# Blocks of an expert layer taken in pairs instead of fours, with two input buffers instead of four

## The chip, the cores and the metric

The kernel runs on one core of a Trainium2 chip. The metric is the time of one execution on the device, in microseconds. Five engines work side by side: TensorE (matrix products and transposes), VectorE, ScalarE, GpSimd and SyncE. Each follows its own instruction stream in order and waits on semaphores for the others. SyncE only issues DMAs. GpSimd also issues DMAs, among them the indirect ones that scatter and gather rows.

## What is computed

Eight sequences of 256 tokens of width 512 pass through a layer with two halves. The first is a cross attention in which each token keeps the 54 largest scores of 256. The second is an expert layer: a router takes 6 of 16 experts for each token, each expert is a gated network of inner width 352, and a shared network of twice that width is applied to every token.

```python
scores = softmax(x @ gate_w.T)
topk_w, topk_ids = top_k(scores, 6)
topk_w = topk_w / (topk_w.sum(-1, keepdims=True) + 1e-20)
combine = einsum('tk,tke->te', topk_w, one_hot(topk_ids, 16))

def body(acc, ew):
    w13_e, w2_e, c_e = ew
    return acc + c_e[:, None] * swiglu(x, w13_e, w2_e), None   # silu(x@g.T) * (x@u.T) @ w2.T
out, _ = scan(body, zeros, (w13, w2, combine.T))
out = out + swiglu(x, sw13, sw2)
```

## The kernel before

**Stages.** The attention, the router and one half of the shared network run batch by batch in the first 300 us. While this goes on, GpSimd scatters each normalised token to six places of `sorted_dram`, one region of rows for each expert. The rest of the kernel is a row of *blocks*. A block is 128 tokens that go through one set of weights (one expert, or one half of the shared network). Blocks 0 to 7 (`FIRST` = 8) are shared ones. From block 8 on come the routed blocks, which read `sorted_dram` and write their result to `y_dram`; then 16 shared blocks, beside which GpSimd gathers six rows of y for each token and VectorE adds them with their weights.

**How many routed blocks.** There is room for 112. How many there are depends on the router: each expert needs its tokens divided by 128, rounded up. VectorE counts them, rounds the sum up to a multiple of `UNROLL` and writes it to `used_end`. All engines loop over groups of `UNROLL` blocks: 96 blocks always (`FIRST_ROUTED` to `FIRST_SPARE`), the groups of the last 16 only if `used` lies behind them (lines 569 to 571 for SyncE, and the same on the others). A block over the real number works on zeros. Zero blocks are stored behind each expert's rows (lines 528 to 530) and, for the rounding, `UNROLL - 1` more behind the last expert (lines 534, 535).

**One block on TensorE** (`group`, from `block_transpose` in line 739). In iteration n it transposes the tokens of block n+1 (line 748), transposes the hidden values of block n-1 (line 770), runs gate and up of block n (line 760, 24 matmuls) and the down projection of block n-1 (line 783, 9 matmuls). ScalarE and VectorE split each transposed tile into a high and a low part (lines 934, 1152). VectorE copies the result of a routed block out of PSUM into `ys` (`take_y`, line 1459), two buffers.

**Input and output.** `xb` holds the token tiles on their way in, `UNROLL` buffers. SyncE loads them: `load_block` (line 504) from `xn2_dram`, `load_sorted` (line 542) from `sorted_dram`. Either waits for `bx_mm`, which counts transposed blocks, to reach n - UNROLL + 1, so that the buffer is free. `store_y` (line 547) waits for `y_taken` and stores `ys`. In the loop SyncE's order is fixed:

```python
def load_and_store(g):
    for j in range(UNROLL):
        n = g * UNROLL + j
        load_sorted(n, j)
        store_y(n - UNROLL, j)
```

**Weights.** Three slots hold weight sets. When the last block of an expert is through its down projection, GpSimd casts the next set from `raw` into the free slot (line 1774, then the low part in line 1776) and issues the DMAs of the set after it (lines 1758 and 1761).

Of the kernel before, what the change touches and what calls it, by code (L numbers as in the profile page):

```python
# [28 lines left out]
I32 = mybir.dt.int32  # L29
# [4 lines left out]
P = 128  # L34
# [3 lines left out]
TILES = TOKENS // P  # L38
TPB = SEQ // P
KC = D // P  # L40
NC = SEQ // P
EXPERTS, TOPK = 16, 6
# [4 lines left out]
INSIDE = 4  # L47
FIRST = TILES - INSIDE * TPB
# [4 lines left out]
SLOT = 2 * WSET  # L53
HALF_A = WSET - 2 * INNER - HC * D
SLOTS = 3
UNROLL = 4
FIRST_ROUTED = FIRST // UNROLL
FIRST_SPARE = (FIRST + ROUTED - EXPERTS) // UNROLL
END_ROUTED = (FIRST + ROUTED) // UNROLL
READY = 3  # L60
# [2 lines left out]
XN2S = 3  # L63
LAST_USES = BATCH // XN2S
RING = 12
EPS = 1e-5
SCALE = float(D) ** -0.5
ROUNDS = -(-KEEP // 8)
# [37 lines left out]
def xattn_moe(nc, x, ctx_n, ctx_t, wq_t, wo_t, beta_q, beta_k, gate, log_tau, gate_w_t,  # L106
              w13, w2, sw13, sw2, out):
    with ExitStack() as stack:
        def sb(name, shape, dt=F32):
            return stack.enter_context(nc.sbuf_tensor(name, shape, dt))  # L110
# [5 lines left out]
        xn2_dram = nc.dram_tensor("xn2_dram", [TOKENS, D], F32, kind="Internal")  # L116
        region_rows = (EXPERTS * REGION_TILES + UNROLL) * P
        sorted_dram = nc.dram_tensor("sorted_dram", [region_rows, D], F32, kind="Internal")
# [3 lines left out]
        acc = sb("acc", [P, TILES, D])  # L122
# [4 lines left out]
        arena = sb("arena", [P, 4096])  # L127
        tab = sb("tab", [P, (RING - WSET // D - 2) * D])

# [56 lines left out]

        xb = [None] * UNROLL
        at = 0
        for j in range(UNROLL):
            xb[j], at = carve(arena, at, D)  # L190
# [7 lines left out]
        ring += [x2[:, c:c + D // SEQ, :].rearrange("p c n -> p (c n)") for c in range(0, KC, D // SEQ)]  # L198
        ring += [tab[:, r * D:(r + 1) * D] for r in range(RING - len(ring))]
        xn2_all = sb("xn2_all", [P, XN2S - 1, TPB, D])  # L200
# [64 lines left out]
        idx = sb("idx", [P, TILES, TOPK], I32)  # L265
        rows_y = sb("rows_y", [P, TILES, TOPK], I32)
        wgt = sb("wgt", [P, TILES, TOPK])
        idx_now = [sb(f"idx_now{h}", [P, 2, TOPK], I32) for h in range(UNROLL // 2)]
        slot_tab = sb("slot_tab", [1, BLOCKS], I32)
        ready_tab = sb("ready_tab", [1, BLOCKS], I32)  # L270
        row_tab = sb("row_tab", [1, BLOCKS], I32)
# [123 lines left out]
        y_stored = [sem(f"y_stored{j}") for j in range(2)]  # L395
        gathered = [sem(f"gathered{r}") for r in range(RING)]
        row_added = sem("row_added")
        out_stored = sem("out_stored")
# [42 lines left out]
        xn2_v = xn2_dram[:, :].rearrange("(t p) n -> p t n", p=P)  # L441
        sorted_v = sorted_dram[:, :].rearrange("(i p) n -> p i n", p=P)
        y_v = y_dram[:, :].rearrange("(i p) n -> p i n", p=P)
        out_v = out.rearrange("(t p) n -> p t n", p=P)
# [9 lines left out]
        def _(sp):  # L454
# [49 lines left out]
            def load_block(n, src, tile, j, free=True):  # L504
                if free:
                    sp.wait_ge(bx_mm, n - UNROLL + 1)
                sp.dma_start(xb[j], src[:, tile, :]).then_inc(xb_in[j], 16)
# [8 lines left out]
            sp.dma_start(raw[:, 0:W13], w13_v[:, 0, :]).then_inc(set1_in, 16)  # L516
            load_down(raw[:, W13:WSET], w2_v, 0, set1_in)
            sp.wait_ge(probs_ready, TILES)
            load_block(2, xn2_v, INSIDE * TPB + 2, 2, free=False)
            load_block(3, xn2_v, INSIDE * TPB + 3, 3, free=False)  # L520
            iteration(BATCH + 1)
            for s in range(XN2S):
                sp.wait_ge(xn2_stored[s], 16 * len(range(s, BATCH, XN2S)))
            for n in range(UNROLL, FIRST):
                load_block(n, xn2_v, INSIDE * TPB + n, n % UNROLL)
            sp.wait_ge(zeros_made, 1)
            sp.wait_ge(pads_ready, 1)
# [19 lines left out]
            def store_y(m, j):  # L547
                sp.wait_ge(y_taken, m + 1)
                sp.dma_start(y_v[:, bass.ds(m - FIRST, 1), :].rearrange("p o n -> p (o n)"), ys[j % 2])\
                  .then_inc(y_stored[j % 2], 16)  # L550
# [5 lines left out]
            with sp.Fori(FIRST_ROUTED, FIRST_ROUTED + 1) as g:  # L556
                for j in range(UNROLL):
                    load_sorted(g * UNROLL + j, j)

            def load_and_store(g):  # L560
                for j in range(UNROLL):
                    n = g * UNROLL + j
                    load_sorted(n, j)
                    store_y(n - UNROLL, j)

            with sp.Fori(FIRST_ROUTED + 1, FIRST_SPARE) as g:
                load_and_store(g)
            used = load_used(sp)
            with sp.Fori(FIRST_SPARE, END_ROUTED) as g:
                with sp.If(used > g * UNROLL):  # L570
                    load_and_store(g)
            for j in range(UNROLL):
                n, m = used + j, used + (j - UNROLL)
                load_block(n, xn2_v, j, j)
                store_y(m, j)
            with sp.Fori(1, TILES // UNROLL) as g:
                for j in range(UNROLL):
                    t = g * UNROLL + j
                    load_block(used + t, xn2_v, t, j)
                    sp.wait_ge(row_added, (t + (1 - UNROLL)) * TOPK)  # L580
                    sp.dma_start(out_v[:, t - UNROLL, :], acc[:, t - UNROLL, :]).then_inc(out_stored, 16)
            for t in range(TILES - UNROLL, TILES):
                sp.wait_ge(row_added, (t + 1) * TOPK)
                sp.dma_start(out_v[:, t, :], acc[:, t, :]).then_inc(out_stored, 16)
            sp.wait_ge(out_stored, 16 * TILES)
# [3 lines left out]
        def _(pe):  # L589
# [149 lines left out]
            def block_transpose(n, j):  # L739

                pe.wait_ge(xb_in[j], ((n - j) // UNROLL + 1) * 16 if isinstance(n, int)
                           else n * (16 // UNROLL) + (16 - j * (16 // UNROLL)))
                if isinstance(n, int) and n == 0:
                    pe.wait_ge(shid_ready, 2 * INSIDE)
                else:
                    pe.wait_ge(bx_lo, n)
                for c in range(KC):
                    mm = pe.transpose(ps_bx[:, c, :], xb[j][:, c * P:(c + 1) * P], ident[:, :])  # L748
                mm.then_inc(bx_mm, 1)
# [134 lines left out]
            transpose_x2(BATCH - 1, 0)  # L884
            hidden_transpose(0)
            transpose_x2(BATCH - 1, 1)
            block_transpose(2, 2)
            gate_up(1, 1, 0)
            ranks(BATCH - 2)
            logits(BATCH - 1)  # L890
# [12 lines left out]
            used = load_used(pe)  # L903
# [241 lines left out]
        def _(dve):  # L1145
            step = Steps(dve, dve_step)
# [314 lines left out]
            def add_row(n, t, j, k):  # L1461

                r = (j * TOPK + k) % RING
                uses = UNROLL * TOPK // RING
                nth = (j * TOPK + k) // RING + 1
                dve.wait_ge(gathered[r], (t - j) * (16 * uses // UNROLL) + 16 * nth)
# [144 lines left out]
            first = FIRST_ROUTED  # L1611
            dve.wait_ge(scattered[XN2S - 1], 16 * TPB * TOPK * LAST_USES)
            dve.wait_ge(xn2_stored[XN2S - 1], 16 * LAST_USES)
            for j in range(UNROLL):
                n = first * UNROLL + j
                front(n, j)
                if j == 0:
                    add_tile(n - 1, UNROLL - 1, TILES - 1)
                else:
                    take_y(n - 1, j - 1, None if j < 3 else 16)  # L1620

            def routed_group(g):
                for j in range(UNROLL):
                    n = g * UNROLL + j
                    front(n, j)

                    m = (j - 1) % UNROLL
                    done = (g - first) * 2 + (m // 2 if j else m // 2 - 2)
                    take_y(n - 1, m, done * 16)

            with dve.Fori(first + 1, FIRST_SPARE) as g:
                routed_group(g)
            used = load_used(dve)
            with dve.Fori(FIRST_SPARE, END_ROUTED) as g:
# [9 lines left out]
            for j in range(UNROLL):  # L1644
                t = TILES - UNROLL + j
# [10 lines left out]
        def _(pool):  # L1656
            step = Steps(pool, pool_step)
# [131 lines left out]
            def rows_of_two(g, j):  # L1789

                step.alone()
                step.did(pool.tensor_copy(idx_now[j // 2][:, :, :], rows_y[:, bass.ds(g * UNROLL + j, 2), :]))

            for b in range(BATCH - 3, BATCH):
                for t in range(TPB):
# [8 lines left out]
            with pool.Fori(0, 4) as m:  # L1804
                step.enter(m, 0, SLOTS)
                for s in range(SLOTS):
                    n = m * SLOTS + (4 + s)

                    done = pool.value_load(end_tab[0:1, bass.ds(m * SLOTS + s, 1)], min_val=FIRST + 1, max_val=FIRST + ROUTED)
# [4 lines left out]
            for n in (16, 17):  # L1814
                done = pool.value_load(end_tab[0:1, n - 4:n - 3], min_val=FIRST + 1, max_val=FIRST + ROUTED)
# [6 lines left out]
            used = load_used(pool)  # L1822
# [1 line left out]
                pool.wait_ge(y_stored[j], used * (16 // 2) - FIRST * (16 // 2))  # L1824
            pool.wait_ge(rows_y_ready, 2)
            def gather(g, first=False):
                for j in range(UNROLL):
                    if j % 2 == 0:
                        rows_of_two(g, j)
                    step.order()  # L1830
                    for k in range(TOPK):
                        i = j * TOPK + k
                        if not (first and i < RING):
                            pool.wait_ge(row_added, g * (UNROLL * TOPK) + (i - RING + 1))
                        step.alone()
                        pool.indirect_dma_start(ring[i % RING], None, y_dram[:, :],  # L1836
                                                bass.IndirectOffsetOnAxis(idx_now[j // 2][:, j % 2, k:k + 1], 0))\
                            .then_inc(gathered[i % RING], 16)
            gather(0, first=True)
            with pool.Fori(1, TILES // UNROLL) as g:  # L1840
                step.enter(g, 1, UNROLL // 2)
                gather(g)
                step.leave(TILES // UNROLL - 1)


# [40 lines left out]
```

## Time and profile before

| | us |
|---|---|
| median of 3 runs | 1276.51 |
| lowest, highest | 1274.89, 1276.69 |
| profiled execution | 1271.94 |
| its span | 1270.3 |

| engine | busy us | share of the span |
|---|---|---|
| TensorE, matmuls | 1144.5 | 90% |
| VectorE | 613.8 | 48% |
| GpSimd | 534.4 | 42% |
| ScalarE | 324.4 | 26% |

Busy shares are averages over stages that differ, so they say little until the span is cut at the stages. The chain of waits follows the work that ended last back to the start. A group's landing time is from the issue of a DMA to its semaphore. All times of rows come from the one profiled execution.

### The profile page before, as it was taken

What the parts mean: (1) busy time and instruction counts of PE and PEld (TensorE: products, weight loads), DVE (VectorE), ACT (ScalarE), POOL (GpSimd) and SP (SyncE); (2) the same over time, 40 slices, a digit from 0 to 9 for tenths busy, and PEclk for the clock granted to TensorE, in tenths of its full rate; (3) what the DMA queues carried; (4) which work ended last, traced back from release to release, by engine and by line L of the source; (5) the groups of instructions that cost most, each with busy time, mean ns of one, the idle gap of its engine ahead of it and who ended that gap; (6) DMA issues with size and microseconds to landing.
All of it is one profiled execution on the core that took longest, in us unless ns stands there. A gap on an engine that the chain in (4) does not pass through costs nothing.

```text
span 1270.3 us, 24034 instructions
## 1 busy us (share of the span) xinstructions
PE 1144.5 (90%) x6862; PEld 1062.5 (84%) x6863; DVE 613.8 (48%) x1453; ACT 324.4 (26%) x603; POOL 534.4 (42%) x384
## 2 busy tenths in 40 slices
PE   5679988968938999999999999999999999997883
PEld 4579988857937999999999999999999999987772
DVE  4767776874632333333333333333333333347775
ACT  3434454323311222222122212222222212211110
POOL 3532445655646444341413422424434030047775
PEclk9899989977978999999999999999999999999996
DMA  7211224336794444244334324424442322247876
GB/s 283 84 51 51 89 82 146 133 149 239 266 349 162 145 142 151 79 146 142 118 116 142 132 93 151 150 75 143 151 151 72 144 83 83 77 140 241 252 244 181
DMA packets 73454, 185.06 MB, mean 146 GB/s; under 512 B 10320, under 2 KB 10320, under 8 KB 70848
## 3 DMA queue, kind: packets, MB, share of 16 engines
q1 hardware_dynamic: 52528, 101.70, 23.4%
q0 software_dynamic: 20880, 82.79, 19.1%
q8 instruction: 23, 0.38, 0.1%
q14 instruction: 23, 0.19, 0.1%
HBM read 113.41 MB, written 71.04 MB: 145 GB/s over the span
## 4 chain that ended last, share of the span: by engine, by line
PE 65%; DMA 5%; issue 4%; POOL 4%; DVE 3%; SPq 2%; ACT 0%; POOLq 0%; DVEq 0%; ACTq 0%
PE ps L760 34%; PE ps L783 18%; PE ps L748 4%; PE ps L770 3%; POOL raw L1836 2%; PE ps L668 2%; DMA tab<-y_dram,idx_now 1%; DMA x<-y_dram,idx_now 1%; DMA sorted_dram<-tab 1%; PE ps L652 1%; POOL x L1836 1%; DVE acc L1471 1%; SPq L529 1%; DMA raw<-y_dram,idx_now 1%; PE ps L707 1%
## 5 line engine op out<-in xcount | busy, mean ns | idle before, releaser
L760 PE MATMUL ps<-slots,tail 128*128 (+1 forms) x3168 | 544.5, 327 | 0.0
L760 PEld LDWEIGHTS ps<-slots,tail 128*128 128x128 f32 x3168 | 510.0, 190 | 0.0
L783 PE MATMUL ps<-slots,tail 128*128 (+1 forms) x1188 | 297.5, 395 | 10.7 <-DVE tail L1152 10.7
L783 PEld LDWEIGHTS ps<-slots,tail 128*128 128x128 f32 x1188 | 221.2, 190 | 50.4 <-DVE tail L1152 10.4
L1774 POOL CAST slots<-raw 128x4352 fp32r<-128x4352 f32 x16 | 61.2, 3825 | 397.3 <-PE ps L783 375.4
L934 ACT ACTIVATE tail<-ps 128x512 fp32r<-128x512 f32 (+2 forms) x280 | 142.9, 559 | 333.1 <-PE ps L748 306.1
L1448 DVE TENSOR_TENSOR arena<-arena,ps 128x352 f32<-128x352 f32 x132 | 68.7, 521 | 329.3 <-ACT arena L1024 329.3
L1152 DVE TENSOR_TENSOR tail<-ps,tail 128x512 fp32r<-128x512 f32 (+2 forms) x280 | 168.9, 638 | 83.6 <-ACT tail L934 83.5
L1024 ACT ACTIVATE arena<-ps 128x352 f32<-128x352 f32 x132 | 61.5, 466 | 421.6 <-PE ps L760 421.6
L1776 POOL TENSOR_TENSOR slots<-raw,slots 128x4352 fp32r<-128x4352 f32 x16 | 153.3, 9582 | 1.4
L1459 DVE COPY arena<-ps 128x512 f32<-128x512 f32 x108 | 74.7, 692 | 120.6 <-PE ps L783 120.6
L748 PE MATMUL ps<-ident,arena 128*128 128x128 f32 x528 | 80.7, 276 | 34.8 <-DMA arena<-sorted_dram 20.8
L748 PEld LDWEIGHTS ps<-ident,arena 128*128 128x128 f32 x528 | 65.0, 142 | 55.8 <-DMA arena<-sorted_dram 21.5
L1699 POOL DMA_INDIRECT sorted_dram<-xn_all,idx_now x72 | 75.1, 1043 | 24.7 <-issue 19.5
L1836 POOL DMA_INDIRECT raw<-y_dram,idx_now x64 | 67.0, 1047 | 23.9 <-issue 14.3
L770 PE MATMUL ps<-ident,arena 128*128 128x128 f32 x396 | 65.6, 275 | 1.8 <-DVE arena L1448 1.8
L630 PE MATMUL ps<-slots 128*128 128x256 f32 x384 | 53.4, 302 | 12.4 <-DVE slots L1152 12.4
L630 PEld LDWEIGHTS ps<-slots 128*128 128x128 f32 x384 | 51.8, 210 | 13.8 <-DVE slots L1152 10.5
L668 PE MATMUL ps<-slots,tail 128*128 128x512 f32 x192 | 52.1, 433 | 9.0 <-DVE tail L1152 6.6
L1471 DVE SCALAR_TENSOR_TENSOR acc<-raw,wgt,acc 128x512 f32<-128x512 f32 (+1 forms) x64 | 47.6, 750 | 22.3 <-DMA raw<-y_dram,idx_now 21.1
L668 PEld LDWEIGHTS ps<-slots,tail 128*128 128x128 f32 x192 | 40.1, 211 | 19.1 <-DVE tail L1152 7.4
L652 PE MATMUL ps<-tail,slots 128*128 128x256 f32 x192 | 35.5, 362 | 19.1 <-DVE tail L1152 19.1
(173 smaller groups left out, 918.9 us busy)
## 6 DMA issues: line engine op xcount, KB each, us to landing
arena<-sorted_dram SPq DMA_DIRECT2D x108, 256.0 KB, 2.6
y_dram<-arena SPq DMA_DIRECT2D x108, 256.0 KB, 2.0
raw<-w POOLq DMA_DIRECT2D x14, 1408.0 KB, 7.0
raw<-w POOLq DMA_DIRECT2D x28, 256.0 KB, 7.5
arena<-xn_dram SPq DMA_DIRECT2D x24, 256.0 KB, 4.3
sorted_dram<-tab SPq DMA_DIRECT2D x19, 256.0 KB, 3.0
acc<-x SPq DMA_DIRECT2D x8, 512.0 KB, 8.8
raw<-ctx_t SPq DMA_DIRECT2D x8, 512.0 KB, 3.5
```

What stands on the lines that cost most here:

```text
L630: mm = pe.matmul(ps_qo[:, j, :], w, a, start=n == 0, stop=n == len(prods) - 1)
L668: mm = pe.matmul(ps_proj[t], o, w, start=n == 0, stop=n == len(prods) - 1)
L748: mm = pe.transpose(ps_bx[:, c, :], xb[j][:, c * P:(c + 1) * P], ident[:, :])
L760: mm = pe.matmul(bank, a[:, c, :], slots[:, bass.ds(off + at, INNER)], start=c == 0 and part == 0 and w == 0, stop=c == KC - 1 and part == 1)
L770: mm = pe.transpose(ps_ht[:, c, :], hid[:, c * P:(c + 1) * P], ident[:, :])
L783: mm = pe.matmul(ps_y[j % 2], a[:, c, :], slots[:, bass.ds(off + at, D)], start=c == 0 and part == 0 and w == 0, stop=c == HC - 1 and part ...
L934: act.activation(dst, src, ACT.Copy).then_inc(done, 1)
L1152: dve.tensor_tensor(dst, src, f32(high), ALU.subtract).then_inc(done, 1)
L1459: dve.tensor_copy(ys[j % 2], ps_y[j % 2]).then_inc(y_taken, 1)
L1699: pool.indirect_dma_start(sorted_dram[:, :], bass.IndirectOffsetOnAxis(idx_now[0][:, t, k:k + 1], 0), xn2[b % XN2S][:, t, :], None).then_i ...
L1776: pool.tensor_tensor(slots[:, at + WSET:at + SLOT], raw[:, :], f32(slots[:, at:at + WSET]), ALU.subtract)\
L1836: pool.indirect_dma_start(ring[i % RING], None, y_dram[:, :], bass.IndirectOffsetOnAxis(idx_now[j // 2][:, j % 2, k:k + 1], 0))\
```

## The change

`UNROLL` becomes 2: groups of two blocks, two `xb` buffers, and the number of routed blocks rounded up to an even one. Three things that hung on `UNROLL` keep their old size: output tiles are stored four tiles behind (`OUT_BEHIND`), the gather goes by fours (`GATHERED`), and VectorE's first routed blocks are written out for four. The store of y, until now of block n - 4 behind the load of block n, is of block n - 3 (`Y_BEHIND`). Before the loop stands one pair of its own, which loads two blocks and stores the first y. One zero block instead of three stands behind the last expert.

```diff
-UNROLL = 4
+UNROLL = 2
+OUT_BEHIND = 4
+Y_BEHIND = 3
+GATHERED = 4
-            load_block(2, xn2_v, INSIDE * TPB + 2, 2, free=False)
-            load_block(3, xn2_v, INSIDE * TPB + 3, 3, free=False)
+            load_block(2, xn2_v, INSIDE * TPB + 2, 0)
+            load_block(3, xn2_v, INSIDE * TPB + 3, 1)
-            for n in range(UNROLL, FIRST):
+            for n in range(4, FIRST):
                 load_block(n, xn2_v, INSIDE * TPB + n, n % UNROLL)
...
+            with sp.Fori(FIRST_ROUTED + 1, FIRST_ROUTED + 2) as g:
+                load_sorted(g * UNROLL, 0)
+                load_sorted(g * UNROLL + 1, 1)
+                store_y(g * UNROLL + (1 - Y_BEHIND), 0)
+
             def load_and_store(g):
                 for j in range(UNROLL):
                     n = g * UNROLL + j
                     load_sorted(n, j)
-                    store_y(n - UNROLL, j)
+                    store_y(n - Y_BEHIND, j + 1)
-            with sp.Fori(FIRST_ROUTED + 1, FIRST_SPARE) as g:
+            with sp.Fori(FIRST_ROUTED + 2, FIRST_SPARE) as g:
                 load_and_store(g)
...
-            for j in range(UNROLL):
-                n, m = used + j, used + (j - UNROLL)
-                load_block(n, xn2_v, j, j)
-                store_y(m, j)
-            with sp.Fori(1, TILES // UNROLL) as g:
+            for t in range(OUT_BEHIND):
+                load_block(used + t, xn2_v, t, t % UNROLL)
+                if t < Y_BEHIND:
+                    store_y(used + (t - Y_BEHIND), t + 1)
+            with sp.Fori(OUT_BEHIND // UNROLL, TILES // UNROLL) as g:
                 for j in range(UNROLL):
                     t = g * UNROLL + j
                     load_block(used + t, xn2_v, t, j)
-                    sp.wait_ge(row_added, (t + (1 - UNROLL)) * TOPK)
+                    sp.wait_ge(row_added, (t + (1 - OUT_BEHIND)) * TOPK)
...
-            for j in range(UNROLL):
+            for j in range(4):
                 n = first * UNROLL + j
                 front(n, j)
...
-                    done = (g - first) * 2 + (m // 2 if j else m // 2 - 2)
+                    done = (g - first) * (UNROLL // 2) + (m // 2 if j else m // 2 - UNROLL // 2)
                     take_y(n - 1, m, done * 16)
-            with dve.Fori(first + 1, FIRST_SPARE) as g:
+            with dve.Fori(first + 2, FIRST_SPARE) as g:
```

## Rows read from the trace of the kernel before

**Rows 1.** Busy times by stretch: PE, PEld, DVE, ACT, POOL, clock, DMA share, GB/s.

```profile
387.00:1120.00 733.00, 732.86 (x4394) 687.20 (x4394) 259.39 (x438) 159.15 (x330) 247.08 (x92) 1.00 0.35 122
1120.00:1270.30 150.30, 112.35 (x616) 99.72 (x614) 103.31 (x159) 22.07 (x46) 102.74 (x104) 0.90 0.71 219
```

**Rows 2.** Chain of waits, one block of the routed stage: start us, us, what.

```profile
555.29 0.44 PE ps L748 x4
555.73 0.33 PE ps L770 x3
556.06 3.84 PE ps L760 x24
559.89 2.06 PE ps L783 x9
561.95 0.44 PE ps L748 x4
```

**Rows 3.** Timeline of GpSimd: start us, us, instruction, idle time before it and releaser.

```profile
442.31 3.83 POOL L1774 CAST slots<-raw 128x4352 fp32r<-128x4352 f32 x1 [17.93 <-PE ps L783]
...
456.50 0.56 POOL L1758 DMA_DIRECT2D raw<-w  x1 [0.69 <-POOL slots L1776]
...
1014.99 3.82 POOL L1774 CAST slots<-raw 128x4352 fp32r<-128x4352 f32 x1 [30.64 <-PE ps L783]
...
1125.81 0.20 POOL L1792 COPY idx_now<-rows_y 128x12 int32<-128x12 int32 x1 [97.33 <-DMA y_dram<-arena]
```

**Rows 4.** Timeline of SyncE's queue in the routed stage, two stores and two loads.

```profile
456.42 0.35 SPq L549 DMA_DIRECT2D y_dram<-arena  x1
458.21 0.34 SPq L545 DMA_DIRECT2D arena<-sorted_dram  x1
463.04 0.36 SPq L549 DMA_DIRECT2D y_dram<-arena  x1
464.31 0.34 SPq L545 DMA_DIRECT2D arena<-sorted_dram  x1
```

**Rows 5.** Loads of line 545: all, then the first and the last slow one.

```profile
L545 SPq DMA_DIRECT2D arena<-sorted_dram x108: 337/338/366, 380.1 to 1090.6; - x108
DMA to landing us min/median/max: 2.4/2.6/8.0
...
L545 SPq DMA_DIRECT2D arena<-sorted_dram x1: 338/338/338, 424.2 to 424.2; - x1
DMA to landing us min/median/max: 8.0/8.0/8.0
...
L545 SPq DMA_DIRECT2D arena<-sorted_dram x1: 338/338/338, 983.7 to 983.7; - x1
DMA to landing us min/median/max: 7.8/7.8/7.8
```

**Rows 6.** Timeline of TensorE behind idle times, and busy times of one such stretch.

```profile
91.03 3.14 PE L652 MATMUL ps<-tail,slots 128*128 128x256 f32 x24 [2.42 <-DVE tail L1152]
...
162.99 5.49 PE L652 MATMUL ps<-tail,slots 128*128 128x256 f32 x24 [3.87 <-DVE tail L1152]
...
203.00 4.58 PE L652 MATMUL ps<-tail,slots 128*128 128x256 f32 x24 [3.60 <-DVE tail L1152]
...
361.78 4.21 PE L783 MATMUL ps<-slots,tail 128*128 128x512 f32 x9 [4.79 <-DVE tail L1152]
...
203.00:206.50 3.50, 3.50 (x17) 3.50 (x18) 3.50 (x14) 2.94 (x6) 2.79 (x3) 0.53 0.60 225
```

**Rows 7.** Entry to the routed blocks: TensorE, SyncE's queue, busy times of one stretch.

```profile
338.09 0.60 PE L748 MATMUL ps<-ident,arena 128*128 128x128 f32 x4
...
334.92 20.51 SPq L530 DMA_DIRECT2D sorted_dram<-tab  x16
...
386.80 1.11 PE L748 MATMUL ps<-ident,arena 128*128 128x128 f32 x4 [20.81 <-DMA arena<-sorted_dram]
...
370.00:375.00 5.00, 0.00 (x0) 0.00 (x0) 0.00 (x0) 0.00 (x0) 0.53 (x1) 0.51 1.02 376
```

More of the change, by code:

```diff
@@ L267, in xattn_moe @@
         wgt = sb("wgt", [P, TILES, TOPK])
-        idx_now = [sb(f"idx_now{h}", [P, 2, TOPK], I32) for h in range(UNROLL // 2)]
+        idx_now = [sb(f"idx_now{h}", [P, 2, TOPK], I32) for h in range(GATHERED // 2)]
         slot_tab = sb("slot_tab", [1, BLOCKS], I32)
@@ L579, in _ @@
                     load_block(used + t, xn2_v, t, j)
-                    sp.wait_ge(row_added, (t + (1 - UNROLL)) * TOPK)
-                    sp.dma_start(out_v[:, t - UNROLL, :], acc[:, t - UNROLL, :]).then_inc(out_stored, 16)
-            for t in range(TILES - UNROLL, TILES):
+                    sp.wait_ge(row_added, (t + (1 - OUT_BEHIND)) * TOPK)
+                    sp.dma_start(out_v[:, t - OUT_BEHIND, :], acc[:, t - OUT_BEHIND, :]).then_inc(out_stored, 16)
+            for t in range(TILES - OUT_BEHIND, TILES):
                 sp.wait_ge(row_added, (t + 1) * TOPK)
@@ L886, in _ @@
             transpose_x2(BATCH - 1, 1)
-            block_transpose(2, 2)
+            block_transpose(2, 0)
             gate_up(1, 1, 0)
@@ L1791, in rows_of_two @@
                 step.alone()
-                step.did(pool.tensor_copy(idx_now[j // 2][:, :, :], rows_y[:, bass.ds(g * UNROLL + j, 2), :]))
+                step.did(pool.tensor_copy(idx_now[j // 2][:, :, :], rows_y[:, bass.ds(g * GATHERED + j, 2), :]))
             for b in range(BATCH - 3, BATCH):
@@ L1826, in gather @@
             def gather(g, first=False):
-                for j in range(UNROLL):
+                for j in range(GATHERED):
                     if j % 2 == 0:
@@ L1833, in gather @@
                         if not (first and i < RING):
-                            pool.wait_ge(row_added, g * (UNROLL * TOPK) + (i - RING + 1))
+                            pool.wait_ge(row_added, g * (GATHERED * TOPK) + (i - RING + 1))
                         step.alone()
@@ L1839, in _ @@
             gather(0, first=True)
-            with pool.Fori(1, TILES // UNROLL) as g:
-                step.enter(g, 1, UNROLL // 2)
+            with pool.Fori(1, TILES // GATHERED) as g:
+                step.enter(g, 1, GATHERED // 2)
                 gather(g)
-                step.leave(TILES // UNROLL - 1)
+                step.leave(TILES // GATHERED - 1)
 def kernel(**inputs):
```

## The prediction

> **What bounds the kernel now.** I read the busy times by stage first. From 387 to 1120 us TensorE is busy 732.86 of 733 us at full clock, while the DMA engines are used a third of the time [rows 1]. This is the loop over the routed blocks, and nothing else can be late there. The chain of waits says what one block costs: four transposes, three transposes, 24 and 9 matmuls, from 555.29 to 561.95, so 6.66 us [rows 2]; 108 blocks run at this pace, and no step of the chain between 402 and 1028 us is longer at the end of a group of four. Behind 1120 us TensorE is busy only 112.35 of 150.3 us [rows 1]: there GpSimd gathers rows of y, from 1125.81 us, once the last y is stored [rows 3], and the end of the kernel hangs on that.
>
> **Two blocks fewer.** GpSimd casts the next weight set when the last block of an expert is through. The 14 casts that wait for TensorE run from 442.31 to 1014.99 us [rows 3], and their spacings are whole multiples of 6.66 us (the first 39.97 us = 6 blocks, and so on). Read so, the experts take 6, 6, 7, 5, 8, 7, 7, 7, 6, 8, 5, 5, 8 and 7 blocks, where the first 6 is the count up to the first cast, 92 in all. The tokens per expert that the reference's own router gives for its inputs, divided by 128 and rounded up, are these fourteen numbers, and 7 and 6 for the last two experts: 105 blocks. The nearest to a boundary among the last two is 643 tokens, three over 640. A group of four rounds 105 up to 108, which is the count of loads in the trace [rows 5]; pairs round it up to 106. Two blocks at 6.66 us leave the path: -13.3 us. The chain behind them (last y stored, then 96 gathered rows) keeps its length and starts earlier. The gathers still go by fours, and the output stores still run four tiles behind.
>
> **Where the slack of the loads goes.** SyncE's program is one queue: load, store of y, load, store. A store waits until VectorE has copied y, so each load goes out when the store ahead of it has been released. Before, store m stands ahead of load m+5; now it stands ahead of load m+4. The copy of y of block m comes right after its down projection, which is when TensorE begins iteration m+2 with the transposes of block m+3. So the load following it used to be due two periods later (m+5) and is now due at the next transposes (m+4), one period. Period 6.66 us. In numbers: with transposes at 455.39 (555.29 less 15 periods of rows 2), the store goes out at 456.42 and the load at 458.21 if SyncE's loop turns between them, and at 464.31, 1.27 us behind the store at 463.04, if it doesn't [rows 4]. The next transposes are due at 462.05 and 468.71. The load now has 3.8 us or 4.4 us to land, where it had 10.5 or 11.1. A load usually lands in 2.6 us [rows 5]. Cover: 1.2 us where the loop turns, 1.8 us otherwise; an ordinary load costs nothing. SyncE's own turn costs 0.52 us more (1.79 against 1.27 us), is inside the 3.8, and now comes at every second load instead of every fourth.
>
> **Fourteen loads that aren't ordinary.** GpSimd issues a weight set (1408 KB and three smaller pieces) 14.2 us after the cast began (442.31 to 456.50) [rows 3], which is two periods and 1.1 us behind the transposes: always just ahead of SyncE's load. The load that follows lands in 7.2 to 8.0 us. There are 14, the first issued at 424.2, the last at 983.7 [rows 5]. I took each one's issue time plus landing, less the next transposes (555.29 plus or minus whole periods). Issue, landing, lateness: 424.2, 8.0, 3.45; 458.2, 7.6, 3.75; 497.5, 7.2, 2.7; 544.2, 7.9, 3.5; 577.4, 7.6, 3.1; 630.7, 7.2, 2.7; 677.4, 7.4, 3.0; 724.7, 7.5, 3.75; 770.6, 7.2, 2.7; 810.6, 7.3, 2.9; 863.9, 7.4, 3.0; 897.1, 7.2, 2.7; 930.5, 7.4, 3.0; 983.7, 7.8, 3.3. Sum 43.6 us. Before, all of it was under the second period; now the transposes stand at the head of TensorE's in-order stream and everything queues behind them. Two of the 14 (458.2 and 724.7) follow a turn of the loop and end 0.9 us later than the others. With pairs it is the loads after an odd last block, seven by the counts above, so five more: +4.5 us. Stalls: **+48 us**. TensorE has no idle time to catch up in. Bounds: 40 us if SyncE reaches some loads before the set, 52 us if each is as late as the latest, 3.75 us.
>
> **What the clock adds.** After idle times of this size TensorE ran for a while at the lower of its two clocks: in the 3.5 us behind an idle time of 3.60 us the granted clock was 0.53, so 1.2 GHz for nearly all of it [rows 6]. With the same 24 matmuls: idle 2.42 us, then 3.14 us, no price; idle 3.60 us, then 4.58 us; idle 3.87 us, then 5.49 us. Idle 4.79 us, then the 9 matmuls of the down projection take 4.21 us [rows 6] instead of 2.06 [rows 2]. Prices 0, 1.4, 2.35 and 2.15 us. The stalls of 2.7 to 4.2 us lie between the first two rows or beside the third, so I take 1.6 us each: **+22 us**. Bounds 0 and 14 times 2.4, 34 us.
>
> **The entry to the routed blocks.** With two buffers the load of block 7 waits until block 5 is transposed, not block 3. Block 5's transposes run at 338.09 us [rows 7]. Behind this load in SyncE's queue stand the 16 zero blocks that begin at 334.92 [rows 7], then the two zero stores to y, the further zero blocks, weight set 2, and the loads of blocks 8 and 9, on which TensorE waits 20.81 us, until 386.80 [rows 7]. They start about 5 us later. Given back: two of the three further zero blocks fall away. Were SyncE's issue the bound, +5.0 less two issues of 1.3 us. But the DMA engines are full there [rows 7], at some 370 GB/s: what is delayed is 5 us of zero blocks at 256 KB in each 1.28 us (20.51 us for 16), 1.0 MB or 2.7 us, less 0.5 MB saved, 1.4 us: +1.3. I take **+2.5 us**, bounds 0 and +5. Blocks 2 to 6 find their two buffers in time: block 3 waits for the transposes of block 1 near 313 us and is due at 324.
>
> **Edits at nothing.** Block 10 and 11 are loaded one by one instead of in a row of four; they are due 8.6 us and more after the first. VectorE's copies wait for the same stores. The skipped pairs (three instead of one group) are passed by sequencers that run ahead of the engines. The end's loads wait for rows added, as before. If those covers were gone, under 1 us each.
>
> **The sum.** -13.3 + 48 + 22 + 2.5 = +59.2 us. The profiled execution took 1271.94 us (span 1270.3); it becomes 1331.1. It lies 4.6 us under the median of the three runs, 1276.51, so the forecast is 1276.5 + 59.2 = **1336 us**.
>
> **Rivals.** (a) *The forecast*, 1336. Chance 0.70. (b) *The stalls come, the clock stays up*: for it speaks the row with 2.42 us idle, against it the other three, all from work as dense. 1276.5 - 13.3 + 48 + 2.5 = 1314. Chance 0.12. (c) *The loads aren't late*: a load and a weight set go through different queues. If the DMA engines served them in turn, a 256 KB load would lose about its own transfer time, at some 370 GB/s 0.7 us: 3.3 us instead of 2.6, under the 3.8 us left. Then 1276.5 - 13.3 + 2.5 = 1266, faster. It decides at a landing of 3.8 us. The 14 landings of 7.2 us and more are against it, and nothing about the two transfers is altered by the change, except the time between issue and need. Chance 0.08. The Trainium skill, "DMA: Bandwidth & Descriptors", section on queues, rings and completion order, says that an engine alternates between its queues packet by packet; by that rule read as fair shares the result would be (c), and the landings of the trace are longer than such shares give. (d) *More turns of the loops cost TensorE something*: 27 turns become some 53. TensorE's chain shows none, SyncE's turn 0.52 us; 26 times 0.52 is 13.5 us, and 1350. Chance 0.06. The Trainium skill, "Runtime: NRT & Kernel Launch", section on instruction fetch, warns that a taken branch breaks the sequential prefetch; by it (d) would hold, and TensorE's even 6.66 us across the turns speaks against. (e) *The spare pairs save nothing*, because the chip counts 107 or 108 blocks: the three counts of the trace and the reference agree on 14 experts, so only the last two could differ; 1349. Chance 0.02. A remainder of 0.02 is within 0.2% of the time before, by partial cancellation.
>
> **How the numbers follow.** The likeliest is (a), 1336 us. The range 1308 to 1356 takes most of (a), (b), and most of (d) and (e), and leaves (c) out: low end = -13.3 + 40 + 5 + 0, high end = -13.3 + 52 + 34 + 5, rounded. A measurement of this kernel can't tell less than about 0.2% from no change. Faster 0.08, same 0.02, slower 0.90.
>
> **What would show it.** In the profile after: 106 loads of sorted blocks; 14 idle times of TensorE of 2.7 to 4.2 us before the transposes of L748, released by the DMA into the input buffer, each soon after a weight set was issued; landings unchanged; a granted clock under 1.00 in slices of the routed stage that now are full; from the last y on, some 145 us as before. The prediction is wrong if those idle times are absent or under 1 us, if ordinary loads stall as well, or if TensorE's period is no longer 6.66 us between them.

## The result, and the profile after

The changed kernel takes 1337.72 us (median of four runs, 1335.83 to 1341.14) against 1275.7 us for the kernel before, now also of four runs: a ratio of 1.0491, 95% interval 1.0465 to 1.0516. The forecast was 1336. Its profiled execution has a span of 1335.4 us, 65.1 us more than before.

The same two stretches as in [rows 1], cut exactly at the first routed transposes and at GpSimd's first gather copy, first before (739.01 and 144.49 us long), then after. Columns as in rows 1.

```profile
386.80:1125.81 739.01, 738.87 (x4429) 692.88 (x4430) 261.76 (x442) 160.30 (x332) 247.28 (x93) 1.00 0.35 121
1125.81:1270.30 144.49, 106.54 (x581) 94.24 (x579) 100.94 (x155) 20.93 (x43) 102.74 (x104) 0.90 0.73 225
```

```profile
389.36:1188.72 799.36, 752.52 (x4343) 703.26 (x4344) 256.89 (x434) 158.87 (x326) 246.92 (x92) 0.96 0.32 111
1188.72:1335.40 146.68, 108.00 (x587) 95.22 (x585) 101.08 (x155) 20.96 (x43) 104.83 (x104) 0.90 0.73 223
```

The routed stretch is 60.35 us longer, TensorE idles 46.8 us in it, and the mean clock granted there is 0.96 instead of 1.00. The entry starts 2.56 us later, the end is 2.2 us longer. The loads and who waits for them, after (the page's list of DMA issues, and TensorE's waits for the routed stretch from the view of the load's line):

```profile
arena<-sorted_dram SPq DMA_DIRECT2D x106, 256.0 KB, 2.7
```

```profile
  PE ps L756: 46.7, 14
...
DMA to landing us min/median/max: 2.3/2.7/8.1
```

106 loads instead of 108, 14 of them late, 46.7 us of waiting, and the landings are those of [rows 5]. Eight of the fourteen stalls in TensorE's timeline, and the entry ahead of them (it answers to [rows 7]):

```profile
389.36 1.12 PE L756 MATMUL ps<-ident,arena 128*128 128x128 f32 x4 [23.02 <-DMA arena<-sorted_dram]
434.86 0.72 PE L756 MATMUL ps<-ident,arena 128*128 128x128 f32 x4 [3.01 <-DMA arena<-sorted_dram]
472.73 1.03 PE L756 MATMUL ps<-ident,arena 128*128 128x128 f32 x4 [2.75 <-DMA arena<-sorted_dram]
...
569.75 1.12 PE L756 MATMUL ps<-ident,arena 128*128 128x128 f32 x4 [3.79 <-DMA arena<-sorted_dram]
608.74 0.66 PE L756 MATMUL ps<-ident,arena 128*128 128x128 f32 x4 [2.93 <-DMA arena<-sorted_dram]
...
719.10 1.12 PE L756 MATMUL ps<-ident,arena 128*128 128x128 f32 x4 [3.80 <-DMA arena<-sorted_dram]
770.15 1.11 PE L756 MATMUL ps<-ident,arena 128*128 128x128 f32 x4 [2.85 <-DMA arena<-sorted_dram]
...
927.09 1.11 PE L756 MATMUL ps<-ident,arena 128*128 128x128 f32 x4 [4.34 <-DMA arena<-sorted_dram]
...
1063.50 1.12 PE L756 MATMUL ps<-ident,arena 128*128 128x128 f32 x4 [3.44 <-DMA arena<-sorted_dram]
```

One of them in the chain of waits (start us, us, what), to be read beside [rows 2]:

```profile
463.47 0.70 DVE arena L1467
...
464.33 0.35 SPq L552
...
465.54 7.15 DMA arena<-sorted_dram
472.69 0.04 issue
472.73 1.03 PE ps L756 x4
473.76 0.64 PE ps L778 x3
474.40 4.76 PE ps L768 x24
479.16 2.06 PE ps L791 x9
481.22 0.44 PE ps L756 x4
```

VectorE's copy of y releases the store, the store lets the load out, the load meets the weight set and lands 7.15 us later, and TensorE begins 0.04 us after that. The block behind the stall takes 8.49 us from transposes to transposes instead of 6.66. GpSimd's issue beside it (its timeline, as in [rows 3]) lies between store and load:

```profile
464.42 0.56 POOL L1766 DMA_DIRECT2D raw<-w  x1 [0.69 <-POOL slots L1784]
```

### The profile page after: what moved, and what is told of

Same layout as the page of the kernel before. It is cut to its first block, busy times and chain, and to the rows that moved or that the text cites. A ratio compares the mean times of both kernels' runs of the same rounds, so it can differ in the third digit from the quotient of the medians.

```text
span 1335.4 us, 24248 instructions
## 1 busy us (share of the span) xinstructions
PE 1159.9 (87%) x6782; PEld 1074.2 (80%) x6783; DVE 609.0 (46%) x1445; ACT 323.0 (24%) x597; POOL 536.5 (40%) x384
## 4 chain that ended last, share of the span: by engine, by line
PE 58%; DMA 13%; issue 4%; DVE 4%; POOL 3%; SPq 3%; ACT 0%; POOLq 0%; DVEq 0%; ACTq 0%
PE ps L768 30%; PE ps L791 15%; DMA arena<-sorted_dram 8%; PE ps L756 4%; PE ps L778 3%; PE ps L676 2%; POOL raw L1844 2%; DMA sorted_dram<-tab 1%; PE ps L660 1%; DMA arena<-xn_dram 1%; POOL x L1844 1%; DVE arena L1467 1%; SPq L532 1%; DMA x<-y_dram,idx_now 1%; DVE acc L1479 1%
## 5 line engine op out<-in xcount | busy, mean ns | idle before, releaser
L756 PE MATMUL ps<-ident,arena 128*128 128x128 f32 x520 | 84.9, 289 | 85.1 <-DMA arena<-sorted_dram 69.7
L756 PEld LDWEIGHTS ps<-ident,arena 128*128 128x128 f32 x520 | 65.8, 147 | 109.7 <-DMA arena<-sorted_dram 76.3
L778 PE MATMUL ps<-ident,arena 128*128 128x128 f32 x390 | 69.2, 290 | 1.4 <-DVE arena L1456 1.4
L1479 DVE SCALAR_TENSOR_TENSOR acc<-raw,wgt,acc 128x512 f32 (+1 forms) x64 | 47.8, 751 | 21.7 <-DMA raw<-y_dram,idx_now 20.1
L778 PEld LDWEIGHTS ps<-ident,arena 128*128 128x128 f32 x390 | 50.4, 150 | 2.8 <-DVE arena L1456 1.9
```

The lines of the kernel that those rows point to most:

```text
L778: mm = pe.transpose(ps_ht[:, c, :], hid[:, c * P:(c + 1) * P], ident[:, :])
```

## The experiments

**The store of y back to n - 4, pairs kept.**

```diff
-Y_BEHIND = 3
+Y_BEHIND = 4
                 load_sorted(g * UNROLL + 1, 1)
-                store_y(g * UNROLL + (1 - Y_BEHIND), 0)
...
-                    store_y(n - Y_BEHIND, j + 1)
+                    store_y(n - Y_BEHIND, j)
...
-                    store_y(used + (t - Y_BEHIND), t + 1)
+                    store_y(used + (t - Y_BEHIND), t)
```

> The changed kernel (pairs, two input buffers), but the store of y is again of block n - 4, so that each load goes out behind the store that is released one period earlier relative to its use. Theory (the store order makes each load due at the next transposes, and 14 loads slowed by a weight set are then late): all 14 idle times before the transposes in the routed stage vanish, the clock stays at 1.00 there, and the two blocks saved remain: 1276.5 - 13.3 + 2.6 (entry) + 0 to 2 = 1266 to 1268 us. Rival (two buffers instead of four are what makes the loads late): the stalls stay, 1330 to 1340 us. Rival (more turns of the loops or instruction fetch cost TensorE something): blocks longer than 6.66 us at every second one, 1270 us and more.

Measured: 1263.37 us beside 1273.25 for the kernel before on that chip, ratio 0.9911 (0.9887 to 0.9936). In time that is a little under the expected 1266 to 1268, because the kernel before was 3 us faster here too. Busy times of its routed stretch:

```profile
390.00:1110.00 720.00, 719.86 (x4311) 674.94 (x4310) 254.52 (x430) 155.83 (x323) 246.38 (x92) 1.00 0.35 123
```

```profile
DMA to landing us min/median/max: 2.3/2.6/8.0
```

TensorE has no idle time and the full clock, with the same two buffers and the same pairs, though some loads still take up to 8.0 us. So in the routed stage neither the number of buffers nor the loops cost anything. Both rivals fall.

**The store of n - 3 alone, in the kernel before.**

```diff
                     load_sorted(g * UNROLL + j, j)
+                store_y(g * UNROLL, 0)
...
-                    store_y(n - UNROLL, j)
+                    store_y(n - 3, j + 1)
...
-                n, m = used + j, used + (j - UNROLL)
-                load_block(n, xn2_v, j, j)
-                store_y(m, j)
+                load_block(used + j, xn2_v, j, j)
+                if j < 3:
+                    store_y(used + (j - 3), j + 1)
```

> The kernel before (groups of four, four input buffers, 108 routed blocks) with one thing changed: the store of y behind the load of block n is of block n - 3 instead of n - 4. Theory of the store order: 14 stalls before the transposes. SyncE's loop turns at every fourth load only, which meets other sets (the first and the sixth as in the kernel before), so the sum is about 44 us instead of 46.7, and the clock adds about 1.9 us each, 27 us: 1276.5 + 44 + 27 = 1347 us (1340 to 1352), entry and tail unchanged. Rival (the number of buffers): no stalls, 1276 us.

Measured: 1348.61 us, ratio 1.0588 (1.056 to 1.0615). TensorE's waits, the entry of 20.7 us among them:

```profile
PE ps L749 <- DMA arena<-sorted_dram: 65.7, 16, 20.7
```

That is 45.0 us in 15 stalls. With four buffers and 108 blocks, this one change of order brings the whole loss. It is also slower than the changed kernel by about what two blocks save: 1.0588 less 1.0491 is 0.97%, 12 us.

**The weight sets made smaller.** In the changed kernel, every piece of the 15 sets loaded by GpSimd is cut to 64 columns, to half, and to three quarters. The rest of each set is left out, so these kernels return other values; they are there for their times only.

```diff
-                pool.dma_start(raw[:, 0:W13], up[:, e, :]).then_inc(w_in, 16)
+                pool.dma_start(raw[:, 0:64], up[:, e, 0:64]).then_inc(w_in, 16)
...
-                    pool.dma_start(raw[0:rows, W13 + c * D:W13 + (c + 1) * D],
-                                   dn[c * P:c * P + rows, e, :]).then_inc(w_in, 16)
+                    pool.dma_start(raw[0:rows, W13 + c * D:W13 + c * D + 64],
+                                   dn[c * P:c * P + rows, e, 0:64]).then_inc(w_in, 16)
```

> The changed kernel, with the 15 weight sets that GpSimd loads in the routed stage cut to 64 columns of each of their four pieces (the other weights keep the values of the set before, so the output is of other weights). Theory (the load collides with the weight set on the DMA engines): every load lands in 2.5 to 3.5 us, no stall, full clock: 1266 to 1269 us. Rival (the 14 slow loads are slowed by something else at that moment, such as GpSimd's issuing of descriptors, which is unchanged here): landings of over 4 us and stalls remain, over 1290 us.

> The changed kernel, with every piece of those 15 weight sets cut to half its columns (the output is of other weights). A set is then 1.1 MB instead of 2.2 MB. Theory: the landing of the 14 loads falls by about half of what the set adds (from 7.5 to about 5 us), the stalls from 3.3 to 0.6 to 1.0 us, 8 to 14 us in all; and such short idle times no longer bring the granted clock down (idle times of 1.2 to 1.7 us between full blocks had no price in the kernel before): 1276 to 1283 us. If the clock falls at these too, 27 us more, about 1303 to 1310 us.

> The changed kernel, with each piece of the 15 weight sets cut to three quarters of its columns (the output is of other weights). Between the half sets (stalls of 0.3 to 1.65 us, 12.8 us in all, some 3 us from the clock) and the whole ones (2.75 to 4.3 us, 46.7 us and 27 us). Stalls expected: 1.5 to 2.8 us, 28 us in all. If the clock's price comes with idle times of about 2 us, it is paid at some of the 14 only, 8 to 18 us: 1264 + 28 + 8 to 18 = 1300 to 1310 us. If it grows in proportion to the idle time, 16 us: 1308. If it comes only from 2.7 us on, next to none: 1292.

Measured: 1264.28, 1277.21 and 1322.85 us (ratios 0.9917, 1.0031 and 1.0383). The view of the load's line with tiny sets, whole trace (TensorE's waits for the loads, and their landings, the longest of which belongs to the entry):

```profile
  PE ps L756: 23.5, 1
...
DMA to landing us min/median/max: 2.4/2.6/6.9
```

The landings from 400 to 1080 us with half sets:

```profile
DMA to landing us min/median/max: 2.4/2.6/5.4
```

and with three-quarter sets:

```profile
DMA to landing us min/median/max: 2.5/2.6/7.6
```

With tiny sets only the entry waits, and from 400 to 1080 us no landing is over 3.2 us. GpSimd still issues four DMAs at the same moments, so it is the set's transfer that slows the load. Half sets bring 13 stalls, 12.7 us in all, as expected. The three-quarter sets were expected at 1300 to 1310 and are slower: 37.2 us of stalls instead of 28, and 19.8 us from the clock. The lateness doesn't grow in proportion to the bytes. These cuts shorten the rows of the set along with its bytes (its largest piece has rows of 11.3 KB whole, 8.4 KB at three quarters, 5.6 KB at half), so they don't tell the two apart.

**The 1408 KB piece cut differently.** All weights are loaded, in six pieces of up to 512 columns, in four of 704 columns, or in four of 32 partitions.

```diff
-                pool.dma_start(raw[:, 0:W13], up[:, e, :]).then_inc(w_in, 16)
+                for at in range(0, P, P // 4):
+                    pool.dma_start(raw[at:at + P // 4, 0:W13], up[at:at + P // 4, e, :]).then_inc(w_in, 16)
...
-                    pool.wait_ge(w_in, n * 64 - 128)
+                    pool.wait_ge(w_in, n * 112 - 224)
```

> The changed kernel, all of its weights, but GpSimd issues the 1408 KB piece of each set as six pieces of at most 512 columns, so that a row of it is 2 KB long like a row of the input load. In the stretch of a slow load of the kernel before, the queue with the weights moved 2.16 MB in 367 packets (5.9 KB each), SyncE's queue 0.86 MB in 467 (1.8 KB each). Theory A (the DMA engines alternate between the queues packet by packet, so the load and the store of y ahead of it get about a quarter of the bandwidth while the set is under way): with equal packets they get half, the 14 loads land in 4 to 5.5 us instead of 7.2 to 8, stalls of 0 to 1.5 us, 1266 to 1285 us. Theory B (the load simply waits for the bytes of the set, however they are cut): landings of over 7 us and stalls of 3 us as before, 1330 to 1340 us.

> The changed kernel, all of its weights; the 1408 KB piece of each set is issued as four pieces of 704 columns on all partitions, so its rows are 2.8 KB long instead of 11.3 KB. It stands beside the run that cuts by partitions: the same number of DMAs, bytes and issues. Theory A (what the load gets of the DMA engines depends on how long the other queue's packets are): landings near those of the six pieces (up to 6.4 us), stalls of 10 to 25 us in all, 1277 to 1300 us, and clearly less than the cut by partitions. Theory C (the six pieces helped only because their issue takes longer, so that the load meets less of a set): both cuts give the same, between 1280 and 1320 us.

> The changed kernel, all of its weights; the 1408 KB piece of each set is issued as four pieces of 32 partitions with all their columns, so its rows stay 11.3 KB long. Theory A (packet length): nearly as slow as the undivided piece, landings over 7 us, 1320 to 1337 us. Theory C (only the pace of the issue matters): the same as the cut by columns.

Measured: 1279.24 (ratio 1.0028, 1.0017 to 1.004), 1296.18 (1.0163, 1.0134 to 1.0193) and 1345.14 us (1.0539, 1.0504 to 1.0574). All packets of a stretch with one set, and packets and megabytes of GpSimd's queue in it: undivided, by columns, by partitions. The stretches are 12, 22 and 22 us long, so their shares and GB/s don't compare.

```profile
DMA packets 928, 3.19 MB, mean 266 GB/s; under 512 B 121, under 2 KB 121, under 8 KB 800
q0 software_dynamic: 368, 2.16, 48.7%
```

```profile
DMA packets 1552, 4.00 MB, mean 182 GB/s; under 512 B 224, under 2 KB 224, under 8 KB 1552
q0 software_dynamic: 544, 2.16, 29.4%
```

```profile
DMA packets 1136, 3.47 MB, mean 158 GB/s; under 512 B 192, under 2 KB 192, under 8 KB 1008
q0 software_dynamic: 416, 2.16, 41.1%
```

The same number of DMAs and bytes gives 49 us of difference by the direction of the cut. Undivided and by partitions, 128 packets are of 8 KB or more (928 less 800, 1136 less 1008), which is one for each partition of the 1408 KB piece, 11.3 KB each. By columns there are none; a row of that piece is 2.8 KB there. SyncE's rows are 2 KB. The pace of the issue is the same in both cuts: the seven DMAs of a usual set take 4.06 and 4.07 us, and in each cut one set of fifteen has a pause of 1.8 or 1.9 us. A usual set by columns, then by partitions:

```profile
737.21 2.31 POOL L1767 DMA_DIRECT2D raw<-w  x4 [0.65 <-POOL slots L1785]
739.56 1.71 POOL L1770 DMA_DIRECT2D raw<-w  x3
```

```profile
706.99 2.24 POOL L1767 DMA_DIRECT2D raw<-w  x4 [0.66 <-POOL slots L1785]
709.34 1.72 POOL L1770 DMA_DIRECT2D raw<-w  x3
```

So between these two cuts the pace can't be the cause (theory C), and the length of the other queue's packets (theory A) fits. The three-quarter sets fit: fewer bytes, but in longer packets than the cut by columns, and 37.2 us of stalls against its 23.1. It isn't a clean proof. The cut also changes the order in which the partitions are filled, which no run separates. The cut by partitions is slower than the undivided piece with the same long packets (landings up to 10.3 against 8.1 us, stalls of 57.9 against 46.7), which stays open. And the six pieces take 5.2 us to issue, so part of their lead over the four by columns may be pace.

**The entry.** In the kernel with the store of n - 4, the load of block 7 moves behind the fourth zero block.

```diff
-            for n in range(4, FIRST):
+            for n in range(4, FIRST - 1):
                 load_block(n, xn2_v, INSIDE * TPB + n, n % UNROLL)
...
                 sp.dma_start(sorted_dram[bass.ds(row, P), :], zeros).then_inc(padded, 16)
+                if e == 3:
+                    load_block(FIRST - 1, xn2_v, INSIDE * TPB + FIRST - 1, (FIRST - 1) % UNROLL)
```

> Pairs with the store of block n - 4, and the load of block 7 moved in SyncE's queue from ahead of the zero blocks to behind the fourth of them. Theory of the entry (the load of block 7 holds SyncE until block 5 is transposed, and everything up to the first sorted load starts about 5 us later, of which 2.6 us reach TensorE): the zero blocks start at about 335 us again, the idle time ahead of the routed blocks ends 2.5 to 4 us sooner (at 385.5 to 387 instead of 389.4), and the time falls by as much, 1259.5 to 1261 beside 1263.4. Rival (the entry is bound by the scatter of the last tokens or by the bandwidth): less than 1 us.

> The kernel of the run with pairs and the store of block n - 4 once more, beside the run with the changed entry, on the same chip: 1263 us give or take 2, and TensorE's idle time ahead of the routed blocks ends at 389 to 390 us.

> A second profile of pairs with the store of block n - 4 and the load of block 7 behind the fourth zero block. The idle time of TensorE ahead of the routed blocks was 20.8 and 20.7 us in the two profiles with the entry of the kernel before, 21.9 to 23.7 us in the seven with the changed entry, 20.6 us in the first profile of this kernel. If the place of the load sets it: 20.3 to 21 us again. If it was chance: anything up to 23.7 us.

Measured: 1260.37 us (1256.7 to 1262.94, ratio 0.9893, 0.9877 to 0.9909) and, without the move, 1263.32 us (ratio 0.9918, 0.9905 to 0.9931); the moved load run once more gave 1263.11, beside 1274.16 for the kernel before on that chip (0.9913). The idle time ahead of the routed blocks, moved and not moved:

```profile
389.07 1.11 PE L757 MATMUL ps<-ident,arena 128*128 128x128 f32 x4 [20.62 <-DMA arena<-sorted_dram]
```

```profile
388.70 1.12 PE L755 MATMUL ps<-ident,arena 128*128 128x128 f32 x4 [23.66 <-DMA arena<-sorted_dram]
```

The expected end at 385.5 to 387 us didn't come: in this profile the work ahead of it ended at 368.5 us (389.07 less 20.62) instead of 365.0, and it was late before the moved load went out. The length of the idle time is the better measure. It is 20.8 and 20.7 us in the two profiles with the old entry, 21.9 to 23.7 us in nine with the changed one (mean 22.8), and 20.6 and 20.1 us in the two with the load moved. Late work ahead doesn't by itself shorten it: in three of the nine that work ended at 369 us or later, and they idle for 21.9 to 23.5 us. The entry's price is about 2 us, and moving one load takes it back in the idle time. In the whole time that isn't shown: the two intervals overlap, and the repeated run is level with the kernel without the move (0.9913 and 0.9918). Behind that stands another bound. SyncE's waits in the entry, moved load:

```profile
SPq L560 <- DMA sorted_dram<-xn_all,idx_now: 9.2, 1, 9.2
...
SPq L560 <- DMA sorted_dram<-tab: 0.3, 1, 0.3
```

SyncE then waits for the scatter of the last tokens, hardly for the zero blocks.

## The prediction, point by point

**Two blocks fewer, -13.3.** 106 loads. The counting of blocks from the spacing of GpSimd's casts and the reference's router gave 105, and the chip rounded it to 106. Pairs with the old store order gain 10.4 us (0.82% by the repeated run; the first had 0.89%), which is 13.3 less the entry's 2 to 3.

**The slack of the loads, +48.** 14 stalls as counted, 46.7 us. Seven follow a turn of SyncE's loop, 3.7 us on average; the six others tied to an expert's end have 3.0. The first of the fourteen is tied to none and has 3.01; its load too follows a turn. The difference is 0.7 us where 0.9 was read before. Ordinary loads cost nothing, as said.

**The clock, +22.** The mechanism was right and the size too small. Taking the distance from stalled transposes to the next ones, less 6.66 us, the fourteen blocks lost 25.1 us, 1.8 each. The routed stretch as a whole gives 60.35 + 13.3 - 46.7 = 26.9 us; the 1.8 us between the two isn't assigned (ends of matmuls are modelled). The term mis-sized is the 1.6 us a stall: it was taken between rows of which one, with 2.42 us idle, had no price. All fourteen stalls were longer than that, and all fourteen paid; the mean of the three other rows is 1.97. The busy times of the ten microseconds around two stalls, a usual one and one of the three dear ones:

```profile
434.00:444.00 10.00, 9.14 (x48) 8.73 (x49) 2.21 (x4) 1.75 (x4) 0.00 (x0) 0.83 0.14 47
```

```profile
569.00:579.00 10.00, 9.25 (x40) 8.86 (x41) 1.67 (x3) 1.55 (x3) 0.00 (x0) 0.69 0.16 57
```

**The entry, +2.5.** The start moved by 2.56 us, of which the idle time shows 2.2; the mean over the profiles is 2.0.

**Edits at nothing.** The end got 2.2 us longer in the profile (144.49 to 146.68), where I had put zero. It isn't the change: the other kernels' ends, from the first gather copy on, are 143.9 us (half sets) to 147.9 us (tiny sets) with the same code there. It is the scatter of single profiles.

**The rivals.** (b), a clock that stays up, fell. (c), loads that aren't late, fell at the landings: 7 to 8 us, the same as before. There I had read the rule of the Trainium skill, "DMA: Bandwidth & Descriptors", section on queues, rings and completion order (an engine alternates between queues packet by packet) as equal shares of bytes. With turns by packet, the queue with packets of 2 KB gets less than the one with packets of 11.3 KB, and the cuts by columns and by partitions are in line with that, with the reserves made above. (d), a price of the loops' turns, fell: TensorE is busy 719.86 of 720 us with pairs and the old store order. The Trainium skill, "Runtime: NRT & Kernel Launch", section on instruction fetch, warns that a taken branch breaks the prefetch, where its target lies outside the pages at hand. That row shows no such stall; whether the targets of these loops lie outside isn't shown. (e) fell with the 106 loads.

**The range.** Its low end of 1308 was added up with the entry's upper bound, +5; with 0 it would be 1303. The terms of its high end give 1354, not 1356. The measured 1337.72 lies inside either.

The sum came out closer than its parts: the errors of the clock (3 to 5 us too little) and of the end (2 us of chance) stand against the medians' smaller distance, 62.0 us, where the profiles have 65.1. Being within 2 us of the time is partly luck.

## What to carry to other kernels

With an in-order issuing engine, as here, the slack of a load is set by what the instruction ahead of it waits for, and less by the number of buffers: count the periods from that release to the use, and compare with the longest landing, not the median. Here a median of 2.6 us fits into 3.8 and fourteen landings of 7 to 8 us do not. Pairs with the store one block further behind need no buffer more and beat both kernels (0.9918; 0.9893 and 0.9913 in the two runs with the load of block 7 moved).

## What the runs showed of the hardware

- **The clock's price comes as a step; in the changed kernel it was over half of the stalls.** In the seven kernels with late loads I took each stall and the block behind it (transposes to transposes, less 6.66 us). Of 34 stalls up to 1.9 us one paid more than 0.1 us. Of 14 between 1.97 and 2.62 us, 11 did. All 47 from 2.72 us on did, 1.35 to 2.9 us, mostly 1.6, whether idle for 2.7 or 6.5 us. So the half sets lost 12.7 us to stalls and 0.8 to the clock, the three-quarter sets 37.2 and 19.8.
- **How a large transfer is cut decides what a small one beside it gets.** The same 2.16 MB, issued from the same point, made the kernel take 1279 us in six pieces by columns, 1296 in four, 1338 undivided, and 1345 in four by partitions. The two cuts in four were issued at the same pace, 4.1 us a set.
